# Attention masks of every tile written by TensorE instead of ScalarE in a fused decoder kernel

## The diff under test

TensorE writes the mask of every tile of self- and cross-attention, two matmuls of 128x512 ahead of each tile's score matmuls, after a wait for the shift of the tile two before. ScalarE's mask copies and their semaphore are gone.

```diff
@@ -294,8 +294,8 @@
             eng.drain().then_inc(stage_end, 1)
             eng.wait_ge(stage_end, 4 * n)
 
-        ATT = ("spread", "scores", "shifted", "exp", "transposed", "evacuated", "weighted", "taken", "seeded", "max", "pad")
-        att = {s: names(s, *ATT[:n]) for s, n in (("self", len(ATT) - 2), ("cross", len(ATT)), ("slots", len(ATT) - 3))}
+        ATT = ("spread", "scores", "shifted", "exp", "transposed", "evacuated", "weighted", "taken", "max", "pad")
+        att = {s: names(s, *ATT[:n]) for s, n in (("self", len(ATT) - 2), ("cross", len(ATT)), ("slots", len(ATT) - 2))}
         LNS = ("stats", "rstd", "y", "yT", "yT_out")
 
 
@@ -354,21 +354,21 @@
             def scores(i):
                 if have_q:
                     have_q(i)
-                if i < 2 and seed:
-                    put_mask(2 * i)
-                    put_mask(2 * i + 1)
+                if seed:
+                    if i >= 2:
+                        pe.wait_ge(s["shifted"], i - 1)
+                    put_mask(2 * (i % 2))
+                    put_mask(2 * (i % 2) + 1)
                 elif i == 0:
                     put_mask(1)
                     put_mask(2)
-                elif not seed:
+                else:
                     put_mask(3)
                 pe.wait_ge(s["spread"], i + 1)
-                if i >= 2:
-                    pe.wait_ge(s["seeded"], i - 1)
                 for g in (0, 1):
                     last = nc.tensor.matmul(bank[:, 2 * (i % 2) + g, :], q_diag[:, i, g],
                                             k_heads[:, i % 2, g].rearrange("p h k -> p (h k)"),
-                                            start=False, stop=True, skip_group_check=i >= 2)
+                                            start=False, stop=True)
                 last.then_inc(s["scores"], 1)
 
             def turn(i):
@@ -408,12 +408,7 @@
                 if i >= 2:
                     weigh(i - 2)
 
-        def att_act(act, s, n, pad, mask, beside=None):
-            def put_mask(i):
-                act.wait_ge(s["shifted"], i - 1)
-                nc.scalar.copy(bank[:, 2 * (i % 2):2 * (i % 2) + 2, :].rearrange("p a (h k) -> p (a h) k", k=S),
-                               mask[:, None, :].to_broadcast([P, H, S])).then_inc(s["seeded"], 1)
-
+        def att_act(act, s, n, pad, beside=None):
             def evac(i):
                 act.wait_ge(s["transposed"], i + 1)
                 if i >= 2:
@@ -430,8 +425,6 @@
                     nc.scalar.activation(pad_exp[:, i % 4], neg_max0[:, i % 4], ACT.Exp).then_inc(s["pad"], 1)
                 act.wait_ge(s["shifted"], i + 1)
                 nc.scalar.activation(probs[:, i % 2], probs[:, i % 2], ACT.Exp).then_inc(s["exp"], 1)
-                if i + 2 < n:
-                    put_mask(i + 2)
             if beside:
                 beside()
             evac(n - 1)
@@ -1082,7 +1075,7 @@
             link = Chain(act, s_act)
             A, cp = nc.scalar.activation, nc.scalar.copy
 
-            att_act(act, att["self"], NT, False, con_at("band"), lambda: ln_act(act, ln["ln1"], 0, 1))
+            att_act(act, att["self"], NT, False, lambda: ln_act(act, ln["ln1"], 0, 1))
 
             act.wait_ge(s_w, 16 * N_W)
             act.wait_ge(s_moe["zeroed"], 16)
@@ -1125,7 +1118,7 @@
                     act.wait_ge(s_wo, q - 1)
                 cp(masked(q), bank[:, q % 2]).then_inc(s_oTs, 1)
 
-            att_act(act, att["cross"], NT, True, con_at("window"), lambda: turned_out(0))
+            att_act(act, att["cross"], NT, True, lambda: turned_out(0))
             for q in range(1, NQ):
                 turned_out(q)
             for q in range(NQ):
@@ -1228,7 +1221,7 @@
             act.wait_ge(s_slot["pe"], 3)
             cp(q_diag[:, 0:NS].rearrange("p t g n -> p (t g n)"), bank[:, 3])
             cp(k_comp[:, 0:NS].rearrange("p t g n -> p (t g n)"), bank[:, 4, 0:256]).then_inc(s_slot["keys"], 1)
-            att_act(act, att["slots"], NS, False, None)
+            att_act(act, att["slots"], NS, False)
             act.wait_ge(s_slot["pe"], 4)
             cp(hT_flat[:, 0:256], bank[:, 7, 0:256]).then_inc(s_slot["act"], 1)
             act.wait_ge(s_slot["pe"], 6)
```

## The computation

```python
# self-attention of layer 0: |query - key| <= 32, no projections
valid = (jnp.abs(rel) <= w) & (k_pos >= 0) & (k_pos < S)
scores = jnp.where(valid[None, None], scores, jnp.float32(-1000000000.0))
p = jax.nn.softmax(scores, axis=-1)
out = jnp.einsum('bhcqk,bhckd->bhcqd', p, vc)
...
# cross-attention of layer 0: causal window of 16 keys, zero padding ahead
scores = jnp.einsum('bhsd,bhswd->bhsw', Q, Kw) / np.sqrt(HD).astype(np.float32)
scores = jnp.where(mask[None, None], scores, -jnp.inf)
attn = jax.nn.softmax(scores, axis=-1)
out = jnp.einsum('bhsw,bhswd->bhsd', attn, Vw)
return out @ Wo.T + bo
...
# the whole: each block is followed by a residual sum and a layer norm
x = _layernorm(x + _L0_attn_ref(x, ...))    # self-attention and a feed-forward block
x = _layernorm(x + _L0_xattn_ref(x, ctx_1024, ...))
x = _layernorm(x + _L0_ffn_ref(x, ...))     # 8 experts, top 2
x = _layernorm(x + _L1_attn_ref(x, ...))
x = _layernorm(x + _L1_xattn_ref(x, ctx_1024, ...))
x = _layernorm(x + _L1_ffn_ref(x, ...))     # 7 chosen rows of each sequence
```

## Where the time went without the edit

| what | value |
|---|---|
| time, median of 3 runs | 525.35 us (524.07 to 526.41) |
| profiled execution, its own time | 519.81 us |
| its span in the profile | 517.6 us |
| mean granted TensorE clock | 0.844 of full |
| PE busy | 375.0 us, 72% |
| DVE busy | 321.3 us, 62% |
| ACT busy | 208.5 us, 40% |
| POOL busy | 214.3 us, 41% |
| mask copies on ACT (line 414) | 28, 28.2 us, mean 1007 ns, idle before them 0.0 us |
| score matmuls (line 369) | 136 records, 72.9 us, mean 662 ns |

### Its profile

How to read it: one execution, slowest core, us unless ns; L and a number is a source line. 1 busy time by engine, 2 the same in 40 slices (tenths; PEclk the granted TensorE clock), 3 DMA queues, 4 the chain that set the end, 5 groups by cost and what they waited for, 6 DMA issues and landing times.

```text
span 517.6 us, 7617 instructions
## 1 busy us (share of the span) xinstructions
PE 375.0 (72%) x2833; PEld 266.5 (51%) x2833; DVE 321.3 (62%) x950; ACT 208.5 (40%) x324; POOL 214.3 (41%) x213
## 2 busy tenths in 40 slices
PE   1797798899767989987126998882555547887682
PEld 0464555587534556576112675662444536883452
DVE  6778868777786788867771010012788789766415
ACT  0566545334446577752112533320545323123322
POOL 7444334532454444303077477773452201620003
PEclk9999989799978899998555998987587755699788
DMA  7992000000000000002001111113300000000002
GB/s 277 417 379 87 1 1 1 3 2 1 1 1 0 1 1 1 3 1 82 1 0 56 31 54 51 53 52 111 82 3 0 0 1 1 0 2 0 1 0 82
DMA packets 17716, 23.85 MB, mean 46 GB/s; under 512 B 2320, under 2 KB 13712, under 8 KB 17040
## 3 DMA queue, kind: packets, MB, share of 16 engines
q1 hardware_dynamic: 15632, 19.17, 10.6%
q0 software_dynamic: 2048, 4.20, 2.7%
HBM read 17.07 MB, written 6.29 MB: 45 GB/s over the span
## 4 chain that ended last, share of the span: by engine, by line
PE 40%; DVE 28%; POOL 12%; ACT 8%; issue 8%; DMA 2%; SPq 0%; DVEq 0%; POOLq 0%; ACTq 0%
PE bank L369 8%; PE bank L392 5%; PE bank L379 4%; DVE probs L475 4%; POOL choice_rows L679 4%; ACT probs L432 3%; POOL q_diag L665 3%; PE bank L878 3%; DVE neg_max L446 2%; PE bank L776 2%; PE bank L885 2%; PE bank L786 2%; POOL rstd L520 2%; PE bank L535 2%; POOL probs L659 2%
## 5 line engine op out<-in xcount | busy, mean ns | idle before, releaser
L342 POOL TENSOR_TENSOR k_heads<-k_comp,con 128x1024 f32<-128x1024 f32 x32 | 61.0, 1907 | 73.6 <-PE bank L369 73.5
L369 PE MATMUL bank<-k_heads,q_diag 128*128 128x512 f32 x136 | 72.9, 662 | 0.4 <-DVE k_heads L342 0.4
L446 DVE TENSOR_REDUCE neg_max<-bank 128x16 f32<-128x1024 f32 x34 | 41.6, 1222 | 34.6 <-PE bank L369 34.6
L519 POOL TENSOR_SCALAR var_e<-mv 128x4 f32<-128x4 f32 x32 | 8.5, 266 | 125.6 <-DVE mv L1500 55.9
L432 ACT ACTIVATE probs<-probs 128x1024 f32<-128x1024 f32 x34 | 35.9, 1056 | 52.8 <-DVE probs L475 52.6
L379 PEld LDWEIGHTS bank<-con,probs 128*128 128x128 f32 x272 | 31.5, 147 | 49.6 <-ACT probs L432 45.4
L379 PE MATMUL bank<-con,probs 128*128 128x128 f32 x272 | 38.5, 287 | 25.1 <-ACT probs L432 25.1
L535 PE MATMUL bank<-con,x_tok 128*128 128x128 f32 x80 | 20.8, 358 | 35.9 <-DVE x_tok L497 20.3
L1480 DVE TENSOR_TENSOR probsT<-bank,mb 128x512 f32<-128x512 f32 x7 | 4.8, 692 | 66.3 <-PE bank L885 66.3
L421 ACT COPY probsT<-bank 128x1024 f32<-128x1024 f32 x34 | 34.4, 1012 | 23.9 <-PE bank L379 23.9
L392 PE MATMUL bank<-v_pair,probsT 128*64 128x18 f32 x1088 | 41.7, 221 | 0.0
(11 more groups left out here) (271 smaller groups left out, 743.4 us busy)
## 6 DMA issues: line engine op xcount, KB each, us to landing
mw<-in_mw SPq DMA_DIRECT2D x2, 2048.0 KB, 14.5
choice_rows<-hT SPq DMA_DIRECT2D x1, 2048.0 KB, 13.3
con<-in_const SPq DMA_DIRECT2D x1, 1328.5 KB, 11.2
k_comp<-in_k_self SPq DMA_DIRECT2D x4, 256.0 KB, 4.9
hT<-in_v_self SPq DMA_DIRECT2D x4, 256.0 KB, 5.4
x_tok<-in_x SPq DMA_DIRECT2D x1, 1024.0 KB, 8.9
ctxT<-in_ctxT SPq DMA_DIRECT2D x1, 1024.0 KB, 8.6
token_rows<-x_tok SPq DMA_DIRECT2D x4, 256.0 KB, 2.3
```

Of the source, the lines that this page charges most:

```text
L342: mult(k_heads[:, i % 2], k_comp[:, i, :, None, :].to_broadcast([P, 2, 8, S]), hm, ALU.mult).then_inc(s["spread"], 1)
L369: last = nc.tensor.matmul(bank[:, 2 * (i % 2) + g, :], q_diag[:, i, g], k_heads[:, i % 2, g].rearrange("p h k -> p (h k)"), start=False, s ...
L446: have_m = link.mark(nc.vector.tensor_reduce(m, sc, AX, ALU.max, negate=True))
```

## Expected

The prediction took a loop through TensorE, VectorE and ScalarE to bound both attention stages, not ScalarE. Early tiles 1.8 us plus 24 others 5.4 us, less 1 us, made some 6 us on 525.35 us: 531.3 us, range 526.0 to 536.0 us.

## Timing with the edit

Slower: a run takes 1.1% more time than it did.

The changed kernel took 531.42 us against 524.86 us before (medians of ten runs each, 526.1 to 534.63 and 519.64 to 526.89), a ratio of 1.011 with a 95% interval of 1.0061 to 1.0158. That is 3.2 to 8.3 us slower. Ratios and their intervals compare the fast runs of each kernel alone (those within 1.5% of its fastest), so they are not the quotients of the medians, and the profiled execution of the changed kernel was a slow one (534.29 us, a span of 532.1 us) while that of before was a fast one. The two spans are not subtracted here; stages and loops at one clock are compared instead.

What follows compares the result with a forecast made beforehand.

Steps and rivals of the forecast that it cites:

- half-clock spell: Attention stages: after a 2.89 us wait TensorE ran at half its clock; one such spell costs about 3 us.
- What ScalarE gave back: Both attention stages: 28 mask copies, 28.2 us, leave ScalarE; no engine waited for them, so close to nothing is gained.
- The price of a mask in the loop: Between weighing and scores on TensorE: a mask pair adds 0.45 us for two tiles, 0.22 us a tile.
- The early tiles: Early in self-attention, TensorE always busy: 4 tiles pay the whole 0.45 us each, 1.8 us.
- the others: The 24 tiles of the attention stages beyond the 4 early ones: 0.22 us each, 5.4 us.
- The 1 us taken off: Attention stages, where VectorE has much other work: the added cost was lowered by 1 us.
- The clock as the rival: TensorE in attention: added matmuls may start or prevent a slow-clock spell, about 3 us each; no chance of its own.
- The other side: Attention stages: masks fill TensorE's waits for the exponential, prevent two slow-clock spells, some 6 us back, 519 us; faster: chance 0.07.

## Review

### Why the prediction was right

The forecast was 531.3 us, some 6 us slower; the kernel took 531.42 us against 524.86 us before, a ratio of 1.011 (1.0061 to 1.0158).

**The main cause.** TensorE's two bf16 mask matmuls stand in the loop that sets the pace of both attention stages: turn, weigh, mask, scores on TensorE, then maximum and shift on VectorE, then the exponential on ScalarE, once for two tiles. The loop of two tiles grew from 9.31 to 9.66 us in self-attention and from 8.61 to 8.95 us in cross-attention. With the same matmuls moved to the place where TensorE waits for the exponential, outside this loop, the two loops went back to 9.31 and 8.61 us, and the kernel took 524.17 us against 525.02 us before the change (ratio 0.9965, interval 0.9921 to 1.0009). With the mask written twice at its place in the loop, the loops grew by another 0.43 us each, to 10.09 and 9.38 us, and the kernel took 534.83 us (ratio 1.0177). So in the loops it is the place that costs, not TensorE's added busy time. The moved masks were not free everywhere: early in self-attention, where TensorE often has no wait, their profiled execution took 1.2 us more than that of before (32.28 against 31.08 us between the same two turnings), and it made this good in that a half-clock spell, some 3 us, was absent from it.

**What ScalarE gave back: nothing, as forecast.** The argument was that no engine waited for the 28 copies, 28.2 us. With the masks left out altogether the kernel took 525.24 us against 525.02 us (ratio 1.0052, interval 1.0014 to 1.0090, slower if anything); with the copies put back beside TensorE's masks it took 530.59 us, as slow as the change.

**The price of a mask in the loop: right in kind, somewhat too high.** The forecast was 0.45 us for two tiles, taken from a pair of masks ahead of scores in the trace before. The loop grew by 0.34 to 0.35 us, 0.17 us a tile. The mask takes 0.54 us of the chain, but the scores behind it take 1.73 us instead of 1.93 us. The weight loads (PEld) suggest why; the first row is of the changed kernel, the second of before:

```profile
78.09 0.41 PEld L369 LDWEIGHTS bank<-k_heads,q_diag 128*128 128x128 f32 x2
```

```profile
75.04 0.30 PEld L369 LDWEIGHTS bank<-k_heads,q_diag 128*128 128x128 f32 x2
```

In the changed kernel the first two loads for the scores began at 78.09 us, beside the mask's matmuls, 0.22 us ahead of the score matmuls at 78.31 us; before, they began at 75.04 us with the score matmuls at 75.05 us. With the masks moved, so that scores follow the weighing again, the scores took 1.91 and 1.93 us of the chain again. That the loads are what shortens them is read from these rows and was not tried apart.

**The early tiles, where TensorE never waits: too high as well.** The forecast was 0.45 us for each of four; a tile there went from 3.89 to 4.17 us, 0.28 us.

**The sum.** The forecast added 1.8 us for early tiles to 5.4 us for the others and took off 1 us where VectorE has other work: 6.2 us. In the profiled executions the masks cost 6.1 us. Self-attention from its second turning to its last went from 67.79 to 70.91 us (23.18 to 90.97 and 23.56 to 94.47 us), 3.1 us; cross-attention from the second tile's mask to the first turned output went from 69.18 to 72.18 us (155.54 to 224.72 and 160.77 to 232.95 us), 3.0 us. The start of each stage is left out, because its first scores, ahead of any mask that the change adds, took 3.12 and 3.49 us in self-attention and 3.20 and 2.17 us in cross-attention. With the masks left out the same two stretches took 67.60 and 69.18 us, with the copies put back 70.84 and 72.15 us.

That the two sums meet is partly luck. Both terms of the forecast were too high by a quarter and more. The 1 us taken off has no row behind it: in a stretch where VectorE has other work five tiles went from 25.67 to 26.59 us, 0.18 us each, no less than in the loops at the end of the stage, 0.17 us. And a pair of tiles with a half-clock spell cost more than the forecast's 0.45 us: in cross-attention it went from 12.27 to 13.23 us, 0.96 us. The difference of the medians is 6.6 us; the interval, 3.2 to 8.3 us, holds all of these.

**The clock as the rival.** The forecast allowed for added matmuls that start or prevent a half-clock spell. Both profiled executions have one such spell in the middle of each stage, inside the stretches of the sum, so it cancels but for the masks that fall into it. Outside these stretches the changed kernel has 2.7 us more at the end of self-attention and at the start of the feed-forward matmuls (1.38 us from the last turning to the first of these, 1.34 us in them). The half-clock turning there, 1.97 us, also shows with the masks left out, so it does not belong to the change. For the feed-forward start this stays open: it took 6.41 to 6.63 us in the profiled executions of all four kernels in which TensorE writes the masks, and 5.25 and 5.14 us in the two others, before the change and with the masks left out. It is as slow with the masks moved, in a kernel that is no slower than before, so it is not the price of their place. Runs with much the same mean granted clock differ as the medians do: at 0.837 the changed kernel took 530.3 to 531.9 us in four runs, and before the change ten runs at 0.836 to 0.839 took 522.8 to 527.1 us.

**The other side did not come.** The forecast named as the strongest way to a faster kernel, 519 us, that the masks fit into TensorE's waits for the exponential and so prevent the two half-clock spells. They did not fit, since they stood behind weighing and ahead of scores, while the wait stands ahead of the turning. Moved there, they did fit in the late loops, and one of the two spells was absent from the one profiled execution; the time, 524.17 us, stayed far from 519 us.

### What to carry to other kernels

Work taken from an engine that nothing waited for was worth nothing here, and work given to an engine was priced by its place in that engine's order: the same 56 matmuls lengthened the loops and cost 1% behind the weighing, and left the loops and the time as they were ahead of the turning. Follow the chain of waits once around the loop, count how many tiles one turn serves, and look for the wait in the receiving engine's order before putting work there. A small matmul ahead of large ones may cost less than its own time; here the next weights loaded beside it.

### What the runs showed of the hardware

**Weight loads go beside another matmul.** Two mask matmuls in the middle of the chain cost 0.43 us where they follow the scores, and a net 0.35 us where the scores follow them. The Trainium skill says in "TensorE: Matmul & The Clock Gate", section "Step-by-step: what each phase is for", that TensorE pulls a weight load ahead of matmuls in flight when the row groups do not conflict or the load goes to the background weight buffer. The loads at 78.09 us, beside the mask, agree; which of the two conditions held no run shows. The Trainium skill gives on the same page, section "Wait — 56ns, not 53.3ns?", 215.7 ns from start to start of matmuls of 512 columns at the higher clock; 0.43 us for two agrees.

**The length of one wait alone does not tell whether the clock falls.** Two rows of PE before the change, and two with the masks left out:

```profile
41.39 1.09 PE L379 MATMUL bank<-con,probs 128*128 128x128 f32 x8 [1.86 <-ACT probs L432]
...
43.46 1.98 PE L369 MATMUL bank<-k_heads,q_diag 128*128 128x512 f32 x4
```

```profile
42.35 1.09 PE L380 MATMUL bank<-con,probs 128*128 128x128 f32 x8 [1.87 <-ACT probs L428]
...
45.02 3.78 PE L370 MATMUL bank<-k_heads,q_diag 128*128 128x512 f32 x4
```

After a wait of 1.86 us the scores ran at 2.4 GHz (granted clock 1.00 from 43.50 to 45.20 us) and took 1.98 us; after one of 1.87 us at the same tile they ran at 1.2 GHz (granted clock 0.50 from 45.10 to 48.50 us) and took 3.78 us.

**Untouched stages moved by 6.4 us.** From the first turned output to the end of the span one profiled execution took 292.9 us before, 292.8 us without masks, 295.7 us with the copies put back, 295.9 us with the masks written twice, 299.0 us with them moved and 299.2 us with the change, though no kernel changes anything there. The two without TensorE's added masks are the shortest; whether that is chance in six executions is not shown. A difference of 1% is read from many runs or from loops at one clock, not from two spans.
